# Reordering the head and the tail of the per-row block of a macaron layer: transposes, hidden layer and normalisation

**Profile.** One profiled execution on the slowest core, in us unless ns is written; L12 is line 12 of the kernel. 1 busy time (PEld: TensorE's weight loads), 2 busy tenths in 40 slices (PEclk: granted clock), 3 DMA queues, 4 the chain that ended last, 5 costly groups with the idle time before them and its releaser, 6 DMA issues.

```text
span 626.9 us, 8026 instructions
## 1 busy us (share of the span) xinstructions
PE 547.9 (87%) x2884; PEld 395.5 (63%) x2884; DVE 437.7 (70%) x796; ACT 215.2 (34%) x350; POOL 140.0 (22%) x131
## 2 busy tenths in 40 slices
PE   1645795999999999999999999999999658899997
PEld 1634474666667666667666666766667544676776
DVE  3566777797786387686567678635885788997752
ACT  0212655222351422261422244233220027635640
POOL 3040010235301324400232420132330233123000
PEclk9767697999999999999999999999999876999999
DMA  9975021000000200000200000030119840002112
GB/s 321 376 308 221 0 85 67 2 0 1 0 35 18 84 1 1 1 35 17 74 10 0 0 0 33 17 117 1 51 51 367 304 134 2 17 34 102 51 51 84
DMA packets 16607, 48.14 MB, mean 77 GB/s; under 512 B 1600, under 2 KB 1856, under 8 KB 15296
## 3 DMA queue, kind: packets, MB, share of 16 engines
q1 hardware_dynamic: 15760, 47.19, 20.2%
q10 hardware_dynamic: 816, 0.54, 0.3%
HBM read 39.33 MB, written 8.39 MB: 76 GB/s over the span
## 4 chain that ended last, share of the span: by engine, by line
PE 53%; DVE 20%; issue 15%; POOL 7%; ACT 4%; DMA 1%; DVEq 0%; POOLq 0%; ACTq 0%
PE bank L370 8%; PE bank L624 7%; PE bank L631 7%; PE bank L372 7%; PE bank L371 7%; PE bank L625 7%; POOL rs L986 3%; PE bank L501 2%; DVE xnw L1165 2%; PE bank L589 2%; DVE h_lo L1176 1%; DVE stats L1049 1%; DVE win_lo L1275 1%; POOL rstd L966 1%; PE bank L521 1%
## 5 line engine op out<-in xcount | busy, mean ns | idle before, releaser
L624 PE MATMUL bank<-xh,win_hi 128*128 128x512 f32 x304 | 136.6, 449 | 0.0
L625 PE MATMUL bank<-xl,win_hi 128*128 128x512 f32 x304 | 119.4, 393 | 0.0
L631 PE MATMUL bank<-xbf,win_lo 128*128 128x512 bf16 x320 | 83.0, 382 | 0.0
L986 POOL TENSOR_TENSOR rs<-ms,neg_half 128x16 f32<-128x16 f32 x16 | 49.2, 3077 | 130.1 <-ACT ms L837 130.1
L624 PEld LDWEIGHTS bank<-xh,win_hi 128*128 128x128 f32 x304 | 57.3, 189 | 17.3
L625 PEld LDWEIGHTS bank<-xl,win_hi 128*128 128x128 f32 x304 | 57.3, 188 | 10.4
L973 POOL TENSOR_TENSOR xa<-xa,b_half 128x512 f32<-128x512 f32 x28 | 41.0, 1484 | 51.8 <-DVE xnw L1165 38.9
L370 PE MATMUL bank<-w_hi,z_hi 128*128 128x512 f32 x128 | 52.0, 406 | 0.5 <-DVE z_lo L1194 0.5
L631 PEld LDWEIGHTS bank<-xbf,win_lo 128*128 128x128 bf16 x320 | 24.8, 98 | 40.8 <-issue 22.0
L372 PE MATMUL bank<-w_hi,z_lo 128*128 128x512 f32 x128 | 50.0, 391 | 0.0
L371 PE MATMUL bank<-w_lo,z_hi 128*128 128x512 f32 x128 | 49.9, 390 | 0.0
(11 more groups left out here) (179 smaller groups left out, 1099.4 us busy)
## 6 DMA issues: line engine op xcount, KB each, us to landing
route_w<-in_switch_w SPq DMA_DIRECT2D x4, 2048.0 KB, 11.2
route_w<-in_switch_w SPq DMA_DIRECT2D x16, 512.0 KB, 15.9
raw<-in_w_in SPq DMA_DIRECT2D x4, 1280.0 KB, 9.1
xa<-in_x SPq DMA_DIRECT2D x4, 1024.0 KB, 5.2
out<-x SPq DMA_DIRECT2D x16, 256.0 KB, 2.0
x_dram<-x1p SPq DMA_DIRECT2D x12, 256.0 KB, 2.0
xa<-x_dram SPq DMA_DIRECT2D x3, 1024.0 KB, 5.7
x_chunk<-in_x SPq DMA_DIRECT2D x2, 1024.0 KB, 24.2
```

Of the source, the lines that this page charges most:

```text
L624: pe.matmul(bank[:], win_hi[:, c, r, k, :], xh[:, k, :], start=(k == 0), stop=False)
L625: pe.matmul(bank[:], win_hi[:, c, r, k, :], xl[:, k, :], start=False, stop=False)
L631: mm = pe.matmul(bank[:], win_lo[:, c, r, k, :], xbf[:, k, :], start=False, stop=(k == KC - 1))
L986: pool.tensor_tensor(rs[:], ms[:], neg_half[:], ALU.pow).then_inc(s_rs, 1)
```

**Timings so far.**

- median of 3 runs: 628.68 us (627.69 to 628.86)
- profiled execution: 628.68 us, its span 626.9 us
- TensorE (PE) busy: 547.9 us, 87%
- VectorE (DVE) busy: 437.7 us, 70%
- ScalarE (ACT) busy: 215.2 us, 34%
- GpSimd (POOL) busy: 140.0 us, 22%
- chain that ended last: PE 53%, DVE 20%, issue 15%, POOL 7%, ACT 4%

**Reference program.**

```python
def ffn(x):                      # 8 experts, top 2 for each row of the batch
    gate, top_idx = top_k(softmax(x.reshape(b, -1) @ switch_w.T + switch_b), 2)
    h = gelu(einsum('bhsd,bkfd->bkhsf', heads(x), w1[top_idx]) + b1[top_idx])   # 16 heads of 32
    o = einsum('bkhsf,bkdf->bkhsd', h, w2[top_idx]) + b2[top_idx]
    return (x + (o * gate).sum(1)) @ w3.T + b3

def attn(x):
    q, k, v, a, g = split(x @ w_in.T, 5)
    q = q * rsqrt(mean(q * q, per head) + eps);  k = tanh(k)
    a = clip(sigmoid(a + 2), 0.6, 0.9995);       u = k * v
    # chunks of 64: prefix = cumprod(a); memory = prefix * (state + cumsum(u / max(prefix, 1e-6)))
    y = sigmoid(g) * (q * memory) + (1 - sigmoid(g)) * v
    return y @ w_out.T

x = x + 0.5 * ffn(layernorm(x))
x = x + attn(layernorm(x))
x = x + 0.5 * ffn(layernorm(x))
```

**Change tried.** In `row_end` the four `t1` transposes now all stand ahead of `hidden` 0 and `hidden` 1, and those two ahead of the last chunks of A0 and A1; A3 is cut after two chunks, not three. ScalarE evicts `t1` chunks 2 and 3 each behind a GELU. VectorE splits chunks 0 and 1 of the transposes in `before` (ahead of `y_low` of the last group), then splits hidden chunk 0 and transposed chunk 2, and only then comes to the adds of A0 and A1. In `w3_norm` of the last tile, `norm1` of tile 2 goes ahead of the aggregate, and `t2_lo` of tile 0 goes from ahead of the residual add to between the variance and `norm1` of tile 3.

```diff
--- before.py
+++ after.py
@@ -651,15 +651,14 @@
                             pe.wait_ge(s_wol, 1)
                         out_tile(b, n, bank, chunks)
 
-                for c in range(2):
+                for c in range(KC):
                     t1(f, c, b, False)
-                    do(f"A{c}", range(KC - 1))
-                t1(f, 2, b, False)
+                    if c < 2:
+                        do(f"A{c}", range(KC - 1))
                 hidden(f, 0, b, False)
+                hidden(f, 1, b, False)
                 for name in ("A0", "A1"):
                     do(name, range(KC - 1, KC))
-                t1(f, 3, b, False)
-                hidden(f, 1, b, False)
                 do("O0")
                 hidden(f, 2, b, False)
                 do("O1")
@@ -673,9 +672,9 @@
                 t2(f, 0)
                 do("W3")
                 t2(f, 1)
-                do("A3", range(KC - 1))
+                do("A3", range(2))
                 t2(f, 2)
-                do("A3", range(KC - 1, KC))
+                do("A3", range(2, KC))
                 t2(f, 3)
 
             pe.wait_ge(s_pc, 1)
@@ -797,10 +796,10 @@
                 t1_out(f, 0)
                 t1_out(f, 1)
                 begun()
+                gelu(f, 0)
                 t1_out(f, 2)
-                gelu(f, 0)
+                gelu(f, 1)
                 t1_out(f, 3)
-                gelu(f, 1)
                 for c in range(KC):
                     z_out(f, c, job(f"O{c}"))
                     if c < 2:
@@ -1208,13 +1207,11 @@
 
             def w3_norm(f, t, job, bank):
 
-                if t == NT - 1:
-                    t2_lo(f, 0)
                 w3_add(f, t, job, bank)
                 ve.wait_ge(s_obf, job + 1)
                 m = own.mark(ve.bn_stats(stats[:, t, :], x1[:, t, :]))
                 own.wait(m)
-                if 1 <= t < NT - 1:
+                if t >= 1:
                     norm1(f, t - 1)
                 else:
 
@@ -1222,7 +1219,7 @@
                 own.do(ve.bn_aggr(mv1[:, t, :], stats[:, t, :]))
                 ve.tensor_scalar(mv1[:, t, 1:2], mv1[:, t, 1:2], LN_EPS, None, ALU.add).then_inc(s_v1, 1)
                 if t == NT - 1:
-                    norm1(f, t - 1)
+                    t2_lo(f, 0)
                     norm1(f, t)
                     for u in range(1, NT):
                         t2_lo(f, u)
@@ -1324,9 +1321,11 @@
                         normalise(b + 1, b + 1)
                     if c == KC - 1:
                         xt_split(b + 1, 0)
+                        xt_split(b + 1, 1)
 
                 attention(b, before)
-                xt_split(b + 1, 1)
+                split_hidden(b + 1, 0, None)
+                xt_split(b + 1, 2)
                 for name in ROW:
                     job, n = job_row(b, name), int(name[1])
                     bank = bank_of(row_base + ROW.index(name), name)
@@ -1343,10 +1342,6 @@
                         w3_norm(b + 1, n, job, bank)
                     elif n < NT - 1:
                         out_add(n, job, bank, x1, x1p)
-                        if n == 0:
-                            split_hidden(b + 1, 0, None)
-                        if n == 1:
-                            xt_split(b + 1, 2)
                     else:
                         out_add(n, job, bank, x1p, x1p)
 
```

**Effect.** Slower: a run takes 1.3% more time than it did.

The changed kernel takes 637.6 us (median of 6 runs, 635.01 to 638.91) against 628.87 us (6 runs, 627.69 to 629.7): 1.3% slower, ratio 1.0131, 95% interval 1.0105 to 1.0156. The forecast was 632.0 us, range 629.3 to 634.0: the direction was right, the size was not. The profiled execution took 635.12 us, near the fastest of the six, so its trace shows less than the median loss.

The account below looks back on a forecast made before the run. TensorE was taken as nearly always busy in the rows, its short row_end gaps ended by VectorE's splits. Three rows of 1.1 us (head 0.7, tail 0.4) add 3.3 to 628.7: 632.0 us, range 629.3 to 634.0.

Parts of the forecast that it names:

- The head of the block: Start of row_end: hidden 0 about 0.7 us later, split of hidden chunk 1 at 279.1 to 279.2; 0.7 us lost per row.
- The failed step: Head of row_end: VectorE's casts, subtractions, xt_split and both adds, from 274.9, put the split of hidden chunk 1 at 279.1 to 279.2.
- The claim that no later slack takes the loss back: Head of row_end: O1, hidden 3, O2 and O3 follow the late split one after another, keeping about 0.7 us lost per row.
- The tail: End of row_end: three more A3 matmuls (0.69 us) ahead of the last transposes delay the next in_part; about 0.4 us lost per row.
- The first FFN: First FFN, ahead of the rows: the later norm1 of tile 3 may add a few tenths.

Follow-up runs that it names:

- the tail edits alone: Kernel before with only the cut of A3 after two chunks and the new order inside w3_norm: 631.62 us, ratio 1.0035.
- the head edits alone: The change without the cut of A3 and the new order inside w3_norm, against the kernel before: 636.33 us, ratio 1.0113.

**Why the prediction was right in direction and wrong in size.**

The head of the block was forecast to lose 0.7 us per row because VectorE's adds of A0 and A1 would push back its own split of hidden chunk 1. It loses 2.05 us, and the main cause is another one: **the second expert layer's first job, O0, writes the PSUM bank that A0 still holds, and waits 2.0 us per row for VectorE's add of A0, which the change put behind the split of hidden chunk 0 and the split of transposed chunk 2.** The idle time of TensorE ahead of O0 was 0.0 us before and 6.1 us over the three rows after. In the old kernel, that move of the two adds alone, with the order on TensorE and ScalarE untouched, made it 5.2 us slower (634.26 us), with 4.9 us of this wait. In the changed kernel, the add of A0 put forward, between the halves of the split, left 1.1 us of wait and took 637.6 us back to 630.2.

The failed step is the sentence that took the split of hidden chunk 1 to start when VectorE's list reached it, at 279.1 to 279.2 us in the row that starts at 205.66 us in the kernel before, and O1 after it. The list did reach it near there (at 279.25; 278.9 once the 0.4 us by which this row began later are taken off), but the split also waits for O0 to have read the single hidden buffer, and O0 itself could not start before the add of A0 had ended. VectorE then stood idle 1.60 us and started at 280.85 (280.5 with the 0.4 us off; before, 278.42). The prediction timed what VectorE does and none of O0's waits. The data that would have shown it were at hand: jobs alternate over two banks, and these two, A0 and O0, use the same one; and in the kernel before, the split at 278.42 already started right behind O0's last matmul, which ended at 278.40. With the prediction's own figures the add of A0 ends one add (0.69 us) before 279.2, near 278.5, and O0 took 2.15 us before (276.27 to 278.42): an estimate of 280.65 for the split, near the 280.5 measured. The Trainium skill, PSUM — Partial Sum Buffer, section "Engine vs sequencer instructions", has the other half of the mechanism, that the queues of ScalarE, VectorE and GpSimd are strict first in, first out; the trace agrees for VectorE, since the add of A0 started at 277.98, directly behind the 0.68 us split ahead of it in the list, though its matmuls were done at 276.0.

What was right in the head: the first hidden product starts late, since the transposes of chunk 3 wait ahead of it, and its GELU 0.4 us late. With TensorE's order in the head put back and the rest as changed (633.9 us), the wait ahead of O0 fell by 0.6 us a row, to 1.4. So this is a share of the loss, the smaller one.

The claim that no later slack takes the loss back held: the w3 product W0 is late by the same 2.05 us as O0.

The tail was forecast to lose 0.4 us per row from three more matmuls ahead of the last transposes. It did: 0.4 us in the changed kernel, 0.39 and 0.32 us in the second and third row with the tail edits alone.

The first FFN was forecast to lose a few tenths. This step failed too: it gained 2.2 us, and 1.8 to 1.9 us in the other four traces that have the edit. The split of tile 0, which had waited 2.25 us for ScalarE, no longer holds up the last residual add. The prediction had looked only at the rows, where that split does not wait and the add waits for TensorE (0.33 us at 301.74 in the kernel before).

Not forecast at all: the clock. In the changed kernel's two traces three of six rows have a stretch of half clock (1.2 GHz) that starts 0.8 to 1.5 us behind the end of O0's wait and costs 1.0 to 1.1 us. With the head edits alone it was one row of three. Where the wait was 1.7 us or shorter (nine rows: TensorE's order put back, the add put forward, the adds alone moved) there was none, nor in the six rows of the two kernels without it. That the wait brings the fall about is argued from this count and was not tested by itself. The Trainium skill, TensorE: Matmul & The Clock Gate, section "Wait — 56ns, not 53.3ns?", gives 215.7 ns from start to start for 512 columns at full clock and 426.7 ns at half; the traces agree at half clock, with 0.43 us; at full clock their matmuls start 0.23 us apart, a little more than the Trainium skill has.

The sum, in the second trace of the changed kernel: 2.4 us in each of three rows (together 7.3), 1.0 for the half clock in row 1, 1.6 for slow matmuls in the first row's projection, 1.1 behind the rows, less 1.6 before the first row: 9.4 us, against a median loss of 8.7 (and 9.4 in another set of runs).

What stays open: with the tail edits alone the kernel took 631.6 us, although its gain ahead of the rows (1.8 us) outweighs its cost in them (1.1 us). The excess in its trace is half clock in the first row's projection (1.6 us) and slower going behind the rows (1.7 us). The first of these was in three of five traces that have the tail edits and in none of three that lack them. The second was also in traces that lack them (with the head edits alone, and with the adds alone moved) and not in the first trace of the changed kernel, so it does not come with the tail edits. Whether the tail edits bring the first about, or it comes and goes from one execution to the next, was not tried; one of the eight runs with the tail edits alone took 628.4 us, the other seven 631.5 to 631.9.

**What to carry to other kernels.**

When an eviction or add is moved back in an engine's list, ask who waits for the buffer that it frees, not only who waits for what it writes: with two banks in rotation the next job but one stands still. Time every job of the busiest engine by all of its waits (operands, bank, buffer) before summing. Putting urgent work ahead of a small job in an engine's list can cost more than it gives, if that small job frees a bank: here a 0.69 us add was put behind 2.8 us of splits (275.24 to 278.06), and the busiest engine stood still for 2.0 us.

**What the hardware showed that was not expected.**

A wait of 2.0 us in the midst of rows in which TensorE is otherwise busy was followed by half clock in four of nine cases; in one of them, row 1 of the changed kernel's second trace, the matmuls slow down 0.8 us after work had resumed (281.52 us after 280.70) and are back at full pace by 285.5. Each such stretch cost its row 1.0 to 1.1 us. Waits of 0.4, 1.4 and 1.6 to 1.7 us were followed by none, in three cases each. The falls hit other rows in another execution of the same kernel (rows 0 and 2, then row 1), so one trace shows only part of what the median holds.
